# Reordering the work between feed-forward stages of a fused sequence-mixer and feed-forward kernel

## The diff under test

It gives x a fifth buffer (a unit's x slots now rotate over five), `w1` a third, and pays with two fewer scan buffers of each kind, one `n2tm` buffer less and setup tiles that share others' memory. The tail of the second feed-forward half is split: its evacuation (`evac_h1`, into new tiles `amo`) is emitted first in the next unit, the rest (`tail_h1`) just before the next unit's `ffn`. The two tiles of a half share one statistics chain. In `bu_scan` the scans of a block are emitted between the products of the blocks; the transposes `t3_one` 0 and 1 move behind `bu_scan`, 2 and 3 behind the first two `ffn1` of the unit, and `n2fm` is tracked by halves. Sums are emitted next to the tiles they read, and the D terms of the next unit right after the mixer part.

```diff
-        sx = [sb(f"sx{r}", [128, 2 * H], F32) for r in range(4)]
-        w1s = [sb(f"w1s{r}", [128, 8 * 512], BF16) for r in range(2)]
+        sx = [sb(f"sx{r}", [128, 2 * H], F32) for r in range(5)]
+        w1s = [sb(f"w1s{r}", [128, 8 * 512], BF16) for r in range(3)]
+        amo = [sb(f"amo{r}", [128, H], F32) for r in range(2)]
-        n2tm = [sb(f"n2tm{r}", [128, H], BF16) for r in range(4)]
+        n2tm = [sb(f"n2tm{r}", [128, H], BF16) for r in range(3)]
-        u1 = [sb(f"u1_{r}", [128, T], F32) for r in range(4)]
-        u2 = [sb(f"u2_{r}", [128, T], F32) for r in range(4)]
+        u1 = [sb(f"u1_{r}", [128, T], F32) for r in range(2)]
+        u2 = [sb(f"u2_{r}", [128, T], F32) for r in range(2)]
...
-        slot_of = {key: i % 4 for i, key in enumerate(halfseq)}
+        slot_of = {key: i % 5 for i, key in enumerate(halfseq)}
...
+        def ln_tile_stats_pair(src0, res0, src1, res1):
+            act(lambda e: e.activation(junk[0][:, :], src0, AF.Square, accum_out=st3[:, 17:18]),
+                reads=[res0], writes=["junk0", "st3t"])
+            act(lambda e: e.activation(junk[0][:, :], src1, AF.Square, accum_out=st3[:, 21:22]),
+                reads=[res1], writes=["junk0", "st3t"])
+            dve(lambda e: e.tensor_scalar(junk[1][:, :], src0, 1.0, None, ALU.mult, ALU.add, accum_out=st3[:, 16:17]),
+                reads=[res0], writes=["junk1", "st3t"])
+            dve(lambda e: e.tensor_scalar(junk[1][:, :], src1, 1.0, None, ALU.mult, ALU.add, accum_out=st3[:, 20:21]),
+                reads=[res1], writes=["junk1", "st3t"])
...
+            act(lambda e: e.activation(wt2[:, 0:2], wt2[:, 0:2], AF.Sqrt), reads=["wt2"], writes=["wt2"])
...
         def bu_scan(u):
+            def scan_tail(b):
+                us = b % 2
+                hp = b % 2
+                dve(lambda e, b=b, us=us: e.tensor_tensor_scan(u1[us][:, :], u1[us][:, :], u1[us][:, :], dlc[:, b:b + 1], ALU.add, ALU.bypass),
+                    reads=[f"u1.{us}", "dlc"], writes=[f"u1.{us}"])
...
+                dve(lambda e, b=b, us=us: e.tensor_tensor(ys[:, b * T:(b + 1) * T], u1[us][:, :], u2[us][:, :], ALU.add),
+                    reads=[f"u1.{us}", f"u2.{us}"], writes=[f"ys.{b}"])
+
             for b in range(4):
...
-                    reads=[PB[bk], "gb"], writes=[f"u2.{b}"])
-            for b in range(4):
-                hp = b % 2
...
+                dve(lambda e, b=b, bk=bk, us=us, hp=hp: e.tensor_tensor(u1[us][:, :], pb[bk][:, :], g_a[:, hp * T:(hp + 1) * T], ALU.mult),
+                    reads=[PB[bk], "ga"], writes=[f"u1.{us}"])
+                dve(lambda e, b=b, bk=bk, us=us, hp=hp: e.tensor_tensor(u2[us][:, :], pb[bk][:, :], g_b[:, hp * T:(hp + 1) * T], ALU.mult),
+                    reads=[PB[bk], "gb"], writes=[f"u2.{us}"])
+                if b >= 1:
+                    scan_tail(b - 1)
+            scan_tail(3)
...
+        def ln3_apply_x1(u, mixt, m, xres, xtiles):
+            mt, mres = mixt[m]
+            tb = m % 2
+            act(lambda e, m=m, mt=mt, tb=tb: e.activation(tt[tb][:, :], mt, AF.Identity,
+                                                          scale=st3[:, 12 + m:13 + m], bias=st3[:, 8 + m:9 + m]),
+                reads=[mres, "st3b.rs", "st3b.nm"], writes=[f"tt{tb}"])
+            dve(lambda e, m=m, tb=tb, xt=xtiles[m]: e.tensor_tensor(xt, xt, tt[tb][:, :], ALU.add),
+                reads=[xres[m], f"tt{tb}"], writes=[xres[m]])
+
+        def ln2_sums(u, m, xres, xtiles):
+            act(lambda e, m=m, xt=xtiles[m]: e.activation(junk[0][:, :], xt, AF.Square, accum_out=st2[:, 4 + m:5 + m]),
+                reads=[xres[m]], writes=["junk0", "st2.q"])
+            dve(lambda e, m=m, xt=xtiles[m]: e.tensor_scalar(junk[1][:, :], xt, 1.0, None, ALU.mult, ALU.add, accum_out=st2[:, m:m + 1]),
+                reads=[xres[m]], writes=["junk1", "st2.s"])
+
...
+        def ln2_apply(u, m, xres, xtiles):
+            nb = m % 3
+            act(lambda e, m=m, nb=nb, xt=xtiles[m]: e.activation(n2tm[nb][:, :], xt, AF.Identity,
+                                                          scale=st2[:, 12 + m:13 + m], bias=st2[:, 8 + m:9 + m]),
+                reads=[xres[m], "st2.rs", "st2.nm"], writes=[f"n2tm{nb}"])
 
...
         def mixer_back(u, next_u):
+            c, s, xres, xtiles = unit_tiles(u)
             mixt = mixes(u)
             cmm_one(u, 0)
             cmm_one(u, 1)
             mix_one(u, 0, mixt)
+            ln3_sums(u, mixt, 0)
             cmm_one(u, 2)
             mix_one(u, 1, mixt)
+            ln3_sums(u, mixt, 1)
             cmm_one(u, 3)
             mix_one(u, 2, mixt)
+            ln3_sums(u, mixt, 2)
             mix_one(u, 3, mixt)
-            ln3_batch(u, mixt)
-            ln2_batch(u)
+            ln3_sums(u, mixt, 3)
+            ln3_math(u)
+            for m in range(4):
+                ln3_apply_x1(u, mixt, m, xres, xtiles)
+                ln2_sums(u, m, xres, xtiles)
             if next_u is not None:
                 t1(next_u)
-            t3_one(u, 0)
-            t3_one(u, 1)
-            t3_one(u, 2)
-            t3_one(u, 3)
+            ln2_math(u)
+            for m in range(3):
+                ln2_apply(u, m, xres, xtiles)
 
         wload_state = {"next": 0}
...
-        def emit_piece_load(g):
+        def emit_w1_load(g):
...
+            piece, wr = g % 8, g % 3
             dma("sp", lambda e, piece=piece, wr=wr: e.dma_start(
                 out=w1s[wr][:, :], in_=s_w1t[piece, :, :]),
                 reads=["s_w1t"], writes=[f"w1s{wr}"], sem=f"dw1{wr}")
...
+        def emit_w2_load(g):
...
+            piece, wr2 = g % 8, g % 2
+            dma("sp", lambda e, piece=piece, wr2=wr2: e.dma_start(
+                out=w2s[wr2][:, :], in_=s_w2t[piece, :, :]),
+                reads=["s_w2t"], writes=[f"w2s{wr2}"], sem=f"dw2{wr2}")
...
 
                 ffn1(0)
-                for hb in range(1, 32):
+                ffn1(1)
+                if hf == 0:
+                    t3_one(u, 2)
+                    t3_one(u, 3)
+                ffn2(0)
+                for hb in range(2, 32):
                     ffn1(hb)
                     ffn2(hb - 1)
                     if (hb - 1) % 4 == 3:
-                        emit_piece_load(gbase + (hb - 1) // 4 + 2)
+                        emit_w1_load(gbase + (hb - 1) // 4 + 3)
+                        emit_w2_load(gbase + (hb - 1) // 4 + 2)
                 ffn2(31)
-                emit_piece_load(gbase + 9)
-                for mg in range(2):
-                    m = hf * 2 + mg
-                    dve(lambda e, mg=mg: e.tensor_tensor(mo[mg][:, 0:H], pcm[mg][:, :], b2rep[:, :], ALU.add),
-                        reads=[PCM[mg][0], PCM[mg][1], "b2rep"], writes=[f"mo{mg}"])
-                    ln_tile_stats(mo[mg][:, 0:H], f"mo{mg}", mg)
...
+                if hf == 0:
+                    for mg in range(2):
+                        dve(lambda e, mg=mg: e.tensor_tensor(mo[mg][:, 0:H], pcm[mg][:, :], b2rep[:, :], ALU.add),
+                            reads=[PCM[mg][0], PCM[mg][1], "b2rep"], writes=[f"mo{mg}"])
+                    ln_tile_stats_pair(mo[0][:, 0:H], "mo0", mo[1][:, 0:H], "mo1")
+                    for mg in range(2):
+                        m = hf * 2 + mg
+                        act(lambda e, mg=mg: e.activation(tt[mg][:, :], mo[mg][:, 0:H], AF.Identity,
+                                                          scale=wt2[:, mg:mg + 1], bias=st3[:, 18 + 4 * mg:19 + 4 * mg]),
+                            reads=[f"mo{mg}", "st3t", "wt2"], writes=[f"tt{mg}"])
...
+        def evac_h1(u):
+            for mg in range(2):
+                dve(lambda e, mg=mg: e.tensor_tensor(amo[mg][:, :], pcm[mg][:, :], b2rep[:, :], ALU.add),
+                    reads=[PCM[mg][0], PCM[mg][1], "b2rep"], writes=[f"amo{mg}"])
+
+        def tail_h1(u):
+            c, s, xres, xtiles = unit_tiles(u)
+            ln_tile_stats_pair(amo[0][:, :], "amo0", amo[1][:, :], "amo1")
+            for mg in range(2):
+                m = 2 + mg
+                act(lambda e, mg=mg: e.activation(tt[mg][:, :], amo[mg][:, :], AF.Identity,
+                                                  scale=wt2[:, mg:mg + 1], bias=st3[:, 18 + 4 * mg:19 + 4 * mg]),
+                    reads=[f"amo{mg}", "st3t", "wt2"], writes=[f"tt{mg}"])
+                dve(lambda e, m=m, mg=mg, xt=xtiles[m]: e.tensor_tensor(amo[mg][:, :], xt, tt[mg][:, :], ALU.add),
+                    reads=[xres[m], f"tt{mg}"], writes=[f"amo{mg}"])
+                tok_tile = c * 4 + 2 + mg
+                dma("gp", lambda e, s=s, tok_tile=tok_tile, mg=mg: e.dma_start(
+                    out=d_out[s].rearrange("(a p) d -> p a d", p=128)[:, tok_tile, :],
+                    in_=amo[mg][:, :]),
+                    reads=[f"amo{mg}"], writes=[], sem=f"do{mg}")
...
         t1(0)
+        dterms(0)
         scan_pre(0)
...
         for u in range(NU):
-            dterms(u)
+            if u >= 1:
+                evac_h1(u - 1)
```

(101 more changed lines are left out.)

241 lines of the change are left out of this document (95 added, 146 removed).

## What the kernel has to compute

```python
def mixer(x):
    Bu = einsum('blh,pht->blpt', x, B_mat)
    _, xs = associative_scan(_binary_operator, (M_exp, F_mat(Bu)), axis=1)
    Cy = einsum('blpt,hpt->blht', xs[..., 256:, :], C_mat)
    return Cy[..., 0] - Cy[..., 1] + x * D_vec

def ffn(x):                       # 1024 -> 4096 -> 1024
    h = gelu(einsum('bsd,hd->bsh', x, binarize(w1)) + b1)
    return einsum('bsh,dh->bsd', h, binarize(w2)) + b2

x = x + layernorm(mixer(layernorm(x)))
x = x + layernorm(ffn(layernorm(x)))
```

## Baseline

| | |
|---|---|
| time before, median of 2 runs | 3964.61 us (3909.26 and 4019.95) |
| time of the profiled execution | 3919.68 us |
| its span on the core shown | 3917.8 us (cores 3896.9 to 3918.1) |
| granted clock by core | 0.831 to 0.862 |
| PE / DVE / ACT busy | 57% / 35% / 36% |
| HBM read / written | 608.27 MB / 67.11 MB |

### Profiler output for the unedited kernel

The page is one execution under the profiler, slowest core; times in us unless marked ns, Lnnn a source line. Parts: engine busy times, 40 slices in busy tenths (PEclk is TensorE's granted clock), DMA queues, the critical chain, the costliest instruction groups (busy, mean ns, idle before and its releaser), DMA issues.

```text
span 3917.8 us, 44409 instructions; the slowest of 8 cores (3896.9 to 3918.1 us)
## 1 busy us (share of the span) xinstructions
PE 2240.7 (57%) x14408; PEld 1409.9 (36%) x14408; DVE 1384.8 (35%) x3154; ACT 1414.5 (36%) x2167; POOL 92.4 (2%) x156
## 2 busy tenths in 40 slices
PE   0000026848484848576766748484848576766766
PEld 0000013525252525343443435252525344433444
DVE  1024046160615344342516160615343342516131
ACT  4530013343434343333434343434343333334333
POOL 0000100000000000000000000000000000000000
PEclk9999997979797979888887979797979788888978
DMA  6677442727273645556463727273645556463745
GB/s 196 201 183 155 110 142 88 265 82 265 88 261 113 237 150 198 189 178 209 150 226 112 254 93 254 90 259 111 234 153 201 186 178 209 152 233 111 248 145 187
DMA packets 177522, 695.04 MB, mean 177 GB/s; under 512 B 78568, under 2 KB 78734, under 8 KB 110480
## 3 DMA queue, kind: packets, MB, share of 16 engines
q1 hardware_dynamic: 151312, 591.53, 46.2%
q0 software_dynamic: 25984, 100.67, 6.9%
HBM read 608.27 MB, written 67.11 MB: 172 GB/s over the span
## 4 chain that ended last, share of the span: by engine, by line
PE 48%; DVE 19%; DMA 16%; issue 9%; ACT 7%; DVEq 1%; ACTq 0%; SPq 0%; POOLq 0%; POOL 0%
PE pb L884 21%; PE pcA L901 11%; PE pcB L901 10%; DMA sx<-x 3%; DMA w2s<-scr_w2t 2%; DVE junk L608 2%; DVE junk L809 2%; DVE junk L779 2%; DVE mo L918 2%; DVE junk L641 2%; PE pb L708 2%; ACT tt L921 2%; DMA scr_w1b<-n1tm 1%; DMA scr_w2b<-n1tm 1%; PE pcA L754 1%
## 5 line engine op out<-in xcount | busy, mean ns | idle before, releaser
L884 PE MATMUL pb<-n2fm,w1s 128*128 128x256 bf16 x8192 | 1074.1, 275 | 12.1 <-DVE u L714 10.0
L891 ACT ACTIVATE gel<-pb,b1col,a1col 128x256 bf16<-128x256 f32 x1024 | 574.8, 564 | 1190.3 <-PE pb L884 1189.8
L884 PEld LDWEIGHTS pb<-n2fm,w1s 128*128 128x128 bf16 x8192 | 807.0, 99 | 333.9 <-issue 33.3
L901 PE MATMUL pcA<-w2s,gel 128*128 128x512 bf16 x2048 | 618.7, 384 | 246.8 <-ACT gel L891 241.0
L901 PE MATMUL pcB<-w2s,gel 128*128 128x512 bf16 x2048 | 618.1, 384 | 0.0
L918 DVE TENSOR_TENSOR mo<-pcA,b2rep 128x1024 f32<-128x1024 f32 x32 | 39.2, 1225 | 1500.8 <-PE pcA L901 1465.3
L901 PEld LDWEIGHTS pcA<-w2s,gel 128*128 128x128 bf16 x2048 | 195.3, 98 | 298.3 <-issue 275.0
L754 PE MATMUL pcA<-cC,ys 128*128 128x512 bf16 x256 | 88.6, 506 | 368.6 <-DVE mo L770 335.4
L901 PEld LDWEIGHTS pcB<-w2s,gel 128*128 128x128 bf16 x2048 | 202.3, 99 | 249.0 <-issue 12.7
L669 PE MATMUL pt<-id,n1tm 128*128 128x128 bf16 x512 | 47.6, 267 | 355.3 <-DVE n1fm L673 335.3
L639 ACT ACTIVATE junk<-sx 128x1024 bf16<-128x1024 f32 x64 | 67.6, 1056 | 415.2 <-DMA sx<-x 411.0
(11 more groups left out here) (272 smaller groups left out, 2284.5 us busy)
## 6 DMA issues: line engine op xcount, KB each, us to landing
w1s<-scr_w1t SPq DMA_DIRECT2D x256, 1024.0 KB, 6.1
w2s<-scr_w2t SPq DMA_DIRECT2D x256, 1024.0 KB, 6.9
sx<-x POOLq DMA_DIRECT2D x32, 1024.0 KB, 8.2
out<-outb POOLq DMA_DIRECT2D x64, 512.0 KB, 2.9
outb<-w SPq DMA_DIRECT2D x32, 512.0 KB, 4.8
tt<-w SPq DMA_DIRECT2D x32, 512.0 KB, 5.5
scr_w1b<-n1tm POOLq DMA_DIRECT2D x8, 1024.0 KB, 7.3
scr_w2b<-n1tm POOLq DMA_DIRECT2D x8, 1024.0 KB, 6.3
```

Source lines behind the costliest of these rows:

```text
L884: pe(lambda e, k=k, bk=bk, wr=wr, hbq=hbq, hf=hf: e.matmul(pb[bk][:, 0:256], w1s[wr][:, k * 512 + hbq * 128: k * 512 + hbq * 128 + 128], n ...
L891: act(lambda e, hb=hb, bk=bk, gs=gs: e.activation(gel[gs][:, :], pb[bk][:, 0:256], AF.Gelu, bias=b1col[:, hb:hb + 1], scale=a1col[:, hb:hb ...
L901: pe(lambda e, hb=hb, mg=mg, ng=ng, wr=wr, gs=gs, hbq=hbq: e.matmul(pcm[mg][:, ng * 512:(ng + 1) * 512], gel[gs][:, mg * 128:(mg + 1) * 12 ...
```

## Expected

The prediction took the matrix engine as the bound only inside the feed-forward halves, elsewhere waiting on vector and scalar work. About plus 1 us a unit, times 16, on about 3,919 gave 3,935 us, range 3,850 to 4,010.

## Measured

New time over old: 1.0181, so slower.

The changed kernel took 3987.99 us (median of 11 runs, 3976.5 to 4138.9) against 3939.58 us for the kernel before (10 runs, 3909.26 to 4091.29). The ratio of the undisturbed runs is 1.0181, with a 95% interval of 1.0124 to 1.0239.

What follows compares the result with a forecast made beforehand.

Steps and rivals of the forecast that it cites:

- plus 1 us a unit: Forecast net per unit, between units and between halves together; times 16 it gave plus 16 us on about 3,919.
- The first mix after the evacuation: Between units: with the tail deferred and x loaded during the feed-forward, the mix moves from 2072.6 to about 2045, minus 27 us.
- The scans, carry, D terms and products ahead of the copies: Between units: this work now stands ahead of the copies the first feed-forward matmul waits for, plus 21 us.
- The alternating chain of applies and sums: Between units: the alternating apply and sum chain adds about 2 us.
- The tail ahead of the first GELU: Start of the feed-forward: the deferred tail stands ahead of the first GELU on the scalar engine, plus 6 us.
- These four together: Between units: mix minus 27, work ahead of the copies plus 21, chain 2, tail 6; net about plus 2 us.
- The pause between halves: Between halves: the 14.5 us wait shrinks by about 3.5, as both tiles' statistics share one chain.
- The x load beside the second half's weights: Second half: 2 MB of x and the store join DMA engines already 84% busy, plus 2 to 3 us.
- The third `w1` buffer: Second half: claimed to hide part of the added DMA traffic of x and the store; no separate size given.
- The strongest way to the other side: Whole kernel: tighter vector chain, prefetched weights absorb x; 6 us gained a unit, about 3,825 us; faster by over 2%: 0.18.

## Looking back

### Why the prediction was wrong in size and close on mechanism

The main cause: the reorder puts the next unit's scans and carry update on the vector engine ahead of the two copies that the first feed-forward matmul waits for. That costs 23 us a unit and gives back most of the 28 us that hiding the x load, its sums and the tail had won there; the deferred tail, now ahead of the first GELU, costs 7 more. With this order alone put into the kernel before, it took 4268.4 us in place of 3907.8. With the order alone restored in the changed kernel (with four scan buffers of each kind again, and two `w1` buffers, which alone leave a unit at 211.8 us where it was 211.7: 3985.7 and 3970.7 us) it took 3685.0 and 3706.5 us, 5.4% less than the kernel before. The order is worth 19 to 23 us in each of 15 units.

That cause was in the forecast, which said 3935 us, range 3850 to 4010: about 16 us more than before. The measured median of 3988 us lies in the range, but the ratio, 1.0181 (1.0124 to 1.0239), is a loss of some 70 us. The side was right and the size was not. The forecast added up plus 1 us a unit and multiplied it by 16. Term by term, per unit:

- The first mix after the evacuation was forecast to come 27 us earlier. Right: 6.8 us in place of 34.8. With x held back until the evacuation, it came after 19.5 us and a unit took 11.6 us more.
- The scans, carry, D terms and products ahead of the copies: plus 21 us. Right: from the last `n1fm` copy to the first feed-forward matmul 34.8 us in place of 11.6 (2 of the 23 are the second layer norm's constants, which moved behind the `n1fm` copies).
- The alternating chain of applies and sums: plus 2 us forecast; from the first mix to the last sum it is 27.4 us in place of 26.6.
- The tail ahead of the first GELU: plus 6 us forecast. The time from the first feed-forward matmul to the second product was 10.2 in place of 3.2 us, plus 7.0. With the tail back behind its evacuation it was 4.7 us.
- These four together were forecast as plus 2 a unit. Measured, the stretch from a unit's end to the first feed-forward matmul fell by 6.2 us (72.5 for 78.7) and the one behind it grew by 7.0: plus 0.8.
- The pause between halves: minus 3.5 forecast, minus 1.15 measured. This is the first step that failed and the term furthest off. It counted the squares on the scalar engine and the sums on the vector engine as side by side, but all four write one tracked name, so the sums waited for both squares. With the names separate the pause was 13.7 us in place of 15.3; that still is minus 2.7 and not 3.5, and the last 0.8 us stay open.
- The x load beside the second half's weights: plus 2 to 3 forecast, plus 1.0 measured; held back, it gave 1.1 back. The third `w1` buffer, which was to hide part of it, hid 0.2 us at most.
- The first omission: the clock. PE pauses twice in the changed kernel, 21.34 us for the copy and 5.51 us for the GELU, and for some 4 us after the second the granted clock is at its lower level, so that the first half takes 56.3 us in place of 54.4. With the second pause gone it took 54.3.
- The second omission: the first unit. The net was multiplied by 16, but the first unit has no x load or tail to hide and pays the scans in full: from its last `n1fm` copy to the first feed-forward matmul 35.0 us in place of 11.3. Setup ended about half a us later as well, so that matmul came 24.2 us later (666.8 for 642.6). The last unit, with no scans behind it, won 8.4 us (from unit end to second product 51.2 us in place of 59.6).

The measured terms add up: 24.2 for the first unit, plus 1.6 for its longer wait for the GELU; 16 × (1.84 − 1.15 + 1.02) = 27.4 for first half, pause and second half; 14 × 0.8 = 11; minus 8.4: 56 us to the last feed-forward matmul, and the traces have 3944.7 against 3889.1, 55.6 us (means of the cores). On the slowest core it is 64.5 us (3982.6 against 3918.1), mostly because the changed kernel's slowest core came to its first feed-forward matmul at 680.1 us, 13 us behind the mean, and the other's at 643.8, 1 us behind.

So the step of the forecast that failed is its sum per unit, plus 1 times 16. A unit measured plus 2.5 (0.8 between units, minus 1.15 in the pause, plus 1.0 for x, plus 1.84 for the clock), and the first unit paid 24 once. That the x load and the work between units came out cheaper than forecast hid part of the two errors. The strongest way to the other side (a vector chain that packs tighter, 6 us gained a unit) did not come.

### What to carry to other kernels

Where an engine runs its queue in order, moving a wait's producer is only worth what then stands ahead of the consumer: before a reorder, list for each copy that frees the matrix engine what is emitted before it on its own engine, and keep work whose result is needed a stage later (here the scans) behind it. Count the first and the last iteration apart, since they may pay the cost and have no gain. A shared tracking name on two engines' accumulators is a wait that no data needs (here 1.6 us a unit). A short second pause behind a long one can cost beyond its own length (here 5.5 us of waiting and 2.0 us more in the half behind it).

### What the runs showed of the hardware

The clock. The windows view (length, busy us of PE, PEld, DVE, ACT and POOL, PEclk, DMA share, GB/s), first the changed kernel on core 1, then the kernel before on core 6:

```profile
1948.00:1951.60 3.60, 3.32 (x16) 2.34 (x17) 3.05 (x10) 0.00 (x0) 0.00 (x0) 0.50 0.00 0
1951.70:1955.00 3.30, 1.02 (x17) 0.84 (x15) 1.00 (x7) 1.49 (x3) 0.00 (x0) 1.00 0.00 0
1955.10:1961.80 6.70, 3.57 (x13) 1.90 (x14) 3.62 (x4) 3.30 (x4) 1.10 (x2) 0.50 0.39 157
1962.00:1970.00 8.00, 8.00 (x56) 5.35 (x55) 0.00 (x0) 2.73 (x5) 0.00 (x0) 1.00 0.53 179
```

```profile
2116.60:2120.00 3.40, 2.24 (x18) 1.54 (x18) 3.11 (x4) 2.25 (x3) 0.00 (x0) 1.00 0.00 0
1980.00:1984.50 4.50, 2.83 (x10) 1.45 (x11) 0.76 (x1) 1.76 (x3) 0.55 (x1) 0.50 0.29 117
```

Before, the feed-forward follows the projection without a long pause and has the full 2.4 GHz (1.00) at once. After, the first 16 matmuls follow a pause of 21 us and run at 0.50, the 1.2 GHz level. The clock then rises to 1.00, falls back to 0.50 in the stretch with the second pause, stays there while PE works again, and is at 1.00 from 1962 on. With the tail back behind its evacuation the pause of 21 us is followed by 3.57 us of matmuls and no further pause, and this cost the half nothing (the 16 matmuls themselves take 1.5 us more than twice 1.04); the same with 5.5 us of waiting behind it cost 2.0 us in the half, in every unit but the first, which has no tail ahead of its GELU. The second halves start at 0.50 in the kernel before too, behind the pause between halves (the row at 1980). Added up over all feed-forward matmuls, PE was busy at the lower level for 67 us before and for 192 us after (means of the cores, from the traces); how much of that is time of the kernel differs by place, as some of it falls beside a wait.

DMA. With x beside the weights the second half moved 309 GB/s at a share of 0.90 (before 269 at 0.84), and PE's waits for `w2` from 1200 to 3600 us rose only from 4.4 us to 18.9; with the x load held back they were 1.3 us. The window of the changed kernel, then the waits rows of the kernel before and of the changed kernel with x held back:

```profile
2029.00:2087.00 58.00, 56.07 (x367) 36.38 (x368) 4.91 (x8) 18.35 (x33) 1.95 (x3) 0.96 0.90 309
```

```profile
PE pcA L901 <- DMA w2s<-scr_w2t: 4.4, 7, 0.9
PE pcA L925 <- DMA w2s<-scr_w2t: 1.3, 4, 0.6
```

A table switch. The Trainium skill ("ScalarE: Activation LUTs", What ACT_TABLE_LOAD costs) gives about 1283 ns for the load and a drain of about 1380 ns with each switch. The load was 1.28 us here. The drain does not show: between units the previous activations end at 1956.10, the load starts at 1956.11 and the GELU behind it at 1957.41, 1.30 us later; in the stretch between halves the load starts at 2022.44 and the square root behind it at 2023.74, again 1.30 us later.
